# Attention block: four places for the split probability tiles, three for the exponentials, the output operands in 24 KB, and three steps moved

## The chip, the cores and the metric

The kernel runs on one core of one Trainium2 chip. The metric is the time of one execution on the device in microseconds (us). It is given as the median of three runs. A profiled execution is a run of its own, with a time of its own.

## The reference

`x` has the shape (16, 512, 32, 32): 16 images (batches), 512 channels, 1024 positions. For each image, all in float32:

```
xn  = group_norm(x, 32 groups) * gamma + beta
qkv = qkv_w (1536 x 512) @ xn + qkv_b          # q, k, v: 8 heads of 64 channels each
att = softmax(q^T k / 8)                       # 1024 x 1024 for each head
h   = att applied to v                         # 512 x 1024
out = x + proj_w (512 x 512) @ h + proj_b
```

## The kernel before, in words

The kernel keeps close to float32 accuracy with narrow types: most operands are split in a high and a low part (`xn_hi`/`xn_lo`, `v_hi`/`v_lo`, `q_hi`/`q_lo` and so on), and each product is three matmuls, high by high, high by low and low by high.

**Steps and pairs.** One image has 64 steps (8 heads by 8 tiles of 128 query positions), taken two by two: a pair `p` (0 to 31) holds two heads' tiles of the same positions. `K` is the step number over all images, `k` the one inside the image. What one step needs, engine by engine:

1. TensorE (PE): scores, a 128 x 1024 tile in PSUM, for two heads at once (`pair_scores`, L879). There are three places for scores.
2. VectorE (DVE): `row_max` (L457), the negated row maximum.
3. ScalarE (ACT): `exp` (L729), exponential with the row sums, written to `prob`, which has two places (`k % 2`).
4. DVE: `recip` (L462 and L465), the scaled reciprocal of the sums.
5. The high part of the normalised probabilities, float16, into `ps`: `high_even` on ACT for even steps (L735), `high_odd` on GpSimd (POOL) for odd steps (L675).
6. DVE: `low` (L469), the low part, from `prob`, the reciprocal and the high part. Its semaphore `s_pl` frees the place in `prob`.
7. SyncE (SP): `transposes` (L571), one DMA transpose of the 128 x 2048 float16 tile `ps[:, k % 3]` into `pt`, the layout that the product with v needs. `pt` has two places, each for a unit of four steps (two heads by 256 positions); the first transpose of a unit waits until PE has used the unit before last (`s_pv`).
8. PE: `prob_v` (L893), half a unit's product with v into `acc` in one pair and the other half in the next. `acc` has one place. In the even pairs ACT copies it to `on_hi` (`out_high`, L740) and DVE writes `on_lo` (`out_low`, L476); PE waits for `on_lo` before it begins the next unit.

**Rings.** `ps` has three places. `high_even` and `high_odd` begin with `staged_free` (L227), which waits until the transpose that read this place before has landed. As 64 is no multiple of 3, the ring is broken between images: place 0 is used by step 63 and by step 0 of the next image, so that step 0 waits there for the transpose of step 63.

**Chunks.** Each pair also carries one chunk of a projection on PE (`chunk_half`, L851 and L863): of q and k (QK), of v (V) or of the output (PROJ), written to the one PSUM place `mix`. ACT evacuates it to `fl` (`evacuate`, L722). POOL splits it one pair later (`split`: L655/L657 for q and k, L662/L664 for v), or adds the residual for the output (L668, the tile `hs`). PROJ chunks of the previous image lie in the pairs 12 to 15 and 20 to 23. The normalisation of the next image is woven in as well: `bn_stats` on DVE in the pairs 3 to 10, small operations on DVE from pair 11 to 16, the scaling of `xs` on ACT in the pairs 17 to 20 (L796), `xn_hi` on ACT (L803) and `xn_lo` on POOL (`x_low`, L644) in the pairs 20 to 23.

**Order in a pair**, written out by hand for each engine:

- DVE: row_max(K+2), row_max(K+3), recip(K+2), low(K+1), low(K+2), recip(K+3), then in even pairs out_low, then the work for the norm.
- ACT: exp(K+2), high_even(K+2), in even pairs out_high, exp(K+3), evacuate, then xs and xn_hi. exp(K) waits for low(K-2).
- POOL: split of the previous chunk, x_low, high_odd(K+3).
- PE: scores of K+2 and K+3 (after exp(K)), prob_v, chunk.
- SP: residual loads and the store of the previous PROJ chunk (which waits for POOL's addition), then the transposes of K+1 and K+2. At the start of each image SP loads the next image's 2 MB into `xs`.

The first and the last image are written out; the 14 between them are one loop (`Fori`) on each engine.

The change touches `staged_free`, `out_place`, `low`, DVE's, ACT's and SP's batch loops, `high_odd`, `exp`, `high_even` and the PROJ operand of `chunk_half`.

Of the kernel before, what the change touches and what calls it, by code (L numbers as in the profile page):

```python
# [21 lines left out]
F32 = mybir.dt.float32  # L22
# [18 lines left out]
def attention_block(nc, x, gamma, beta, qkv_w, qkv_b, proj_w, proj_b, out):  # L41
# [24 lines left out]
    with ExitStack() as ctx:  # L66
# [10 lines left out]
        ps = sb("ps", [P, RING, 2, T], F16)  # L77
# [9 lines left out]
        prob = sb("prob", [P, 2, T], F32)  # L87
        on_hi = sb("on_hi", [P, 2 * CB * T], F16)
        on_lo = sb("on_lo", [P, 2 * CB * T], F16)
# [99 lines left out]
        def parity(b):  # L189
            return b % 2  # L190
# [40 lines left out]
        def staged_free(engine, b, k):  # L231

            first = isinstance(b, int) and b == 0
            if k >= RING:
                prev, unit = k - RING, UNITS * b + (k - RING) // 4
            elif first:
                return
            else:
                prev = (STEPS - 1, STEPS - 3, STEPS - 2)[k]
                unit = UNITS * b + prev // 4 - UNITS  # L240
            engine.wait_ge(s_pt[prev % 4], 16 * (unit + 1))

        def out_place(par, u):
            return bass.ds(par * (CB * T) + (u // 4 * T + u % 4 * QT), QT)
# [12 lines left out]
        def _(dve):  # L257
# [209 lines left out]
            def low(K, k, highs):  # L467
                dve.wait_ge(s_ph_odd if k % 2 else s_ph_even, highs)
                dve.scalar_tensor_tensor(out=ps[:, k % RING, 1, :], in0=prob[:, k % 2, :], scalar=rcp[:, k % 4:k % 4 + 1],  # L469
                                         in1=ps[:, k % RING, 0, :], op0=ALU.mult,  # L470
# [15 lines left out]
            def batch(b):  # L486
                first, last = isinstance(b, int) and b == 0, isinstance(b, int) and b == B - 1
                norm = None if last else Norm(b + 1)
                for k in range(0, STEPS, 2):
# [8 lines left out]
                    low(K + 1, k + 1, HALF_STEPS * b + k // 2 + 1)  # L498
                    if more:
# [3 lines left out]
                    if p % 2 == 0 and not (first and p < 4):  # L503
                        unit, u = unit_at(b, p - 1)
                        out_low(unit, parity(b if p >= 4 else b + 1), u)
# [23 lines left out]
        def _(sp):  # L529
# [33 lines left out]
            def transposes(b, k):  # L563
# [7 lines left out]
                sp.dma_start_transpose(out=dst, in_=ps[:, k % RING].rearrange("p l t -> p (l t)")).then_inc(s_pt[k % 4], 16)  # L571
# [3 lines left out]
            def batch(b):  # L575
# [4 lines left out]
                for k in range(0, STEPS, 2):  # L580
                    p = k // 2
                    if not first:
# [16 lines left out]
                    transposes(b, k + 1)  # L599
# [24 lines left out]
        def _(pool):  # L624
# [45 lines left out]
            def high_odd(b, k):  # L670
# [4 lines left out]
                pool.tensor_scalar(ps[:, k % RING, 0, :], prob[:, 1, :], rcp[:, k % 4:k % 4 + 1], 1.0,  # L675
# [42 lines left out]
        def _(act):  # L718
# [6 lines left out]
            def exp(K, k, ring_full=True):  # L725
                act.wait_ge(s_max, K + 1)
                if ring_full:
                    act.wait_ge(s_pl, K - 1)
                act.activation(prob[:, k % 2, :], scores[:, k % RING, :], ACT.Exp, bias=nmax[:, k % 4:k % 4 + 1],  # L729
# [273 lines left out]
```

## Time and profile before

| | us |
|---|---|
| median of 3 runs | 3957.12 (3944.55 to 3962.36) |
| the profiled execution | 3961.7 |
| its span | 3959.9 |
| DVE busy | 3245.8 (82%) |
| PE busy | 3161.6 (80%) |
| ACT busy | 2361.3 (60%) |
| POOL busy | 1560.2 (39%) |

The span runs from the first to the last instruction of the program. Busy is the time in which an engine executes; waits on semaphores and the issue of DMAs are not busy. A pair's turn is read from the start of its first `row_max` to that of the next pair. Times in the rows are counted from the start of the span.

### The profile page before, as it was taken

How to read it: one execution, taken by the hardware profiler on the slowest of the kernel's cores; microseconds unless marked ns; L12 is line 12 of the kernel's file. 1: busy time of each engine (PE TensorE's matmuls, PEld its weight loads, DVE VectorE, ACT ScalarE, POOL GpSimd, SP SyncE). 2: the span in 40 equal slices, each digit the busy share in tenths (PEclk: the TensorE clock that was granted, in tenths of full speed). 3: DMA queues.
4: the chain of work that ended last, by engine and by line, in shares of the span. 5: the costliest groups of instructions: out<-in, count | busy, mean ns of one | idle time of the engine just before them, and what ended most of it. 6: DMA issues, size and time to landing. Idle time of an engine off the chain costs nothing.

```text
span 3959.9 us, 78374 instructions
## 1 busy us (share of the span) xinstructions
PE 3161.6 (80%) x26216; PEld 1997.3 (50%) x26216; DVE 3245.8 (82%) x5073; ACT 2361.3 (60%) x3513; POOL 1560.2 (39%) x1483
## 2 busy tenths in 40 slices
PE   4778888887888877888788787887888788787886
PEld 3545455554555545555454454544555455554653
DVE  7888879878797887978879788887988879788884
ACT  4665655656556565666656566565565655656663
POOL 2333343433334333344433434334343333434442
PEclk9999999999999999999999999999999999999998
DMA  2989899898998989989899898988989899998997
GB/s 71 175 149 170 165 165 168 161 167 165 166 161 165 167 167 165 170 157 178 164 166 172 166 164 166 168 169 169 166 163 171 168 161 165 165 170 168 157 192 151
DMA packets 2180403, 648.53 MB, mean 164 GB/s; under 512 B 2136640, under 2 KB 2136640, under 8 KB 2179904
## 3 DMA queue, kind: packets, MB, share of 16 engines
q1 hardware_dynamic: 2179904, 642.41, 87.9%
q8 instruction: 248, 4.06, 0.5%
q14 instruction: 251, 2.06, 0.2%
HBM read 71.84 MB, written 33.55 MB: 27 GB/s over the span
## 4 chain that ended last, share of the span: by engine, by line
DVE 28%; issue 24%; DMA 16%; ACT 13%; PE 11%; POOL 4%; SPq 3%; DVEq 0%; ACTq 0%; POOLq 0%
DMA pt<-ps 16%; DVE ps L469 10%; DVE small L457 9%; ACT prob L729 7%; ACT ps L735 5%; PE mix L863 3%; PE acc L893 3%; PE scores L879 3%; SPq L571 2%; DVE part L462 2%; POOL ps L675 2%; DVE rcp L465 2%; PE mix L851 1%; POOL hs L668 1%; DVE xstat L362 1%
## 5 line engine op out<-in xcount | busy, mean ns | idle before, releaser
L729 ACT ACTIVATE prob<-scores,small 128x1024 f32<-128x1024 f32 x1024 | 1138.6, 1112 | 1017.6 <-DVE small L457 852.6
L469 DVE SCALAR_TENSOR_TENSOR ps<-prob,rcp,ps 128x1024 f16<-128x1024 f32 x1024 | 1383.0, 1361 | 356.7 <-ACT ps L735 239.0
L675 POOL TENSOR_SCALAR ps<-prob,rcp 128x1024 f16<-128x1024 f32 x512 | 572.3, 1118 | 1974.9 <-DVE rcp L465 1677.3
L457 DVE TENSOR_REDUCE small<-scores 128x1 f32<-128x1024 f32 x1024 | 1202.1, 1215 | 101.6 <-PE scores L879 53.2
L893 PE MATMUL acc<-pt,v_hi 128*64 128x256 f16 x8192 | 785.2, 292 | 433.7 <-DVE on_lo L476 405.5
L735 ACT ACTIVATE ps<-prob,rcp 128x1024 f16<-128x1024 f32 x512 | 588.4, 1149 | 470.7 <-DMA pt<-ps 290.5
L893 PEld LDWEIGHTS acc<-pt,v_hi 128*64 128x64 f16 x8192 | 471.2, 116 | 633.8 <-issue 505.2
L893 PE MATMUL acc<-pt,v_lo 128*64 128x256 f16 x4096 | 627.9, 291 | 0.0
L879 PE MATMUL scores<-k_hi,q_hi 64*128 64x512 f32 x2048 | 469.5, 455 | 173.4 <-ACT prob L729 125.6
L879 PE MATMUL scores<-k_hi,q_lo 64*128 64x512 f32 x2048 | 415.5, 401 | 0.0
L722 ACT ACTIVATE fl<-mix,bias,inv 128x512 f32<-128x512 f32 x505 | 389.7, 772 | 43.0 <-PE mix L863 40.4
L879 PE MATMUL scores<-k_lo,q_hi 64*128 64x512 f32 x2048 | 413.7, 400 | 0.0
L879 PEld LDWEIGHTS scores<-k_hi,q_hi 64*128 64x128 f32 x2048 | 196.5, 188 | 396.6 <-issue 200.8
L863 PE MATMUL mix<-xn_hi,wt_hi 128*128 128x512 f16 x1016 | 284.4, 406 | 67.7 <-POOL xn_lo L644 37.2
L893 PEld LDWEIGHTS acc<-pt,v_lo 128*64 128x64 f16 x4096 | 273.1, 118 | 2.5
L863 PE MATMUL mix<-xn_lo,wt_hi 128*128 128x512 f16 x1016 | 273.0, 393 | 0.0
L863 PE MATMUL mix<-xn_hi,wt_lo 128*128 128x512 f16 x1016 | 267.3, 386 | 0.0
L644 POOL TENSOR_TENSOR xn_lo<-xs,xn_hi 128x1024 f16<-128x1024 f32 x64 | 137.9, 2155 | 287.5 <-ACT xn_hi L803 259.4
L462 DVE TENSOR_SCALAR part<-sums 128x1 f32<-128x1 f32 x1024 | 156.5, 153 | 113.7 <-ACT prob L729 17.6
L879 PEld LDWEIGHTS scores<-k_hi,q_lo 64*128 64x128 f32 x2048 | 198.8, 190 | 47.3
L879 PEld LDWEIGHTS scores<-k_lo,q_hi 64*128 64x128 f32 x2048 | 199.8, 191 | 23.5
L729 ACT ACTIVATION_READ_ACCUMULATOR prob<-scores,small 128x1 f32 x1024 | 197.9, 193 | 0.0
(108 smaller groups left out, 3430.5 us busy)
## 6 DMA issues: line engine op xcount, KB each, us to landing
xs<-in_x SPq DMA_DIRECT2D x16, 2048.0 KB, 8.2
hs<-in_x SPq DMA_DIRECT2D x128, 256.0 KB, 3.2
out<-hs SPq DMA_DIRECT2D x128, 256.0 KB, 2.3
pt<-ps SPq DMA_TRANSPOSE x1024, 4.5
pt<-in_L_conv_qkv_w SPq DMA_DIRECT2D x12, 256.0 KB, 2.6
pt<-in_L_conv_proj_w SPq DMA_DIRECT2D x4, 256.0 KB, 2.5
pt<-in_L_conv_gn_gamma SPq DMA_DIRECT2D x1, 256.0 KB, 3.7
pt<-in_L_conv_gn_beta SPq DMA_DIRECT2D x1, 256.0 KB, 4.5
```

The lines of the kernel that those rows point to most:

```text
L457: dve.tensor_reduce(nmax[:, k % 4:k % 4 + 1], scores[:, k % RING, :], AX.X, ALU.max, negate=True).then_inc(s_max, 1)
L462: dve.tensor_scalar(part[:, k % 4:k % 4 + 1], sums[:, k % 4:k % 4 + 1], 1.0 / P_SCALE, None, ALU.mult).then_inc(s_part, 1)
L465: dve.reciprocal(rcp[:, k % 4:k % 4 + 1], part[:, k % 4:k % 4 + 1]).then_inc(s_rcp, 1)
L469: dve.scalar_tensor_tensor(out=ps[:, k % RING, 1, :], in0=prob[:, k % 2, :], scalar=rcp[:, k % 4:k % 4 + 1], in1=ps[:, k % RING, 0, :], op ...
L644: pool.tensor_tensor(xn_lo[:, c, :], xs[:, c, :], xn_hi[:, c, :], ALU.subtract).then_inc(s_xlo, 1)
L675: pool.tensor_scalar(ps[:, k % RING, 0, :], prob[:, 1, :], rcp[:, k % 4:k % 4 + 1], 1.0, ALU.mult, ALU.mult).then_inc(s_ph_odd, 1)
L722: act.activation(flat, mix[:] if bank is None else bank, ACT.Identity, scale=inv[:, t:t + 1], bias=bias[:, t:t + 1]).then_inc(s_ev, 1)
L729: act.activation(prob[:, k % 2, :], scores[:, k % RING, :], ACT.Exp, bias=nmax[:, k % 4:k % 4 + 1], scale=1.0, accum_out=sums[:, k % 4:k % ...
L735: act.activation(ps[:, k % RING, 0, :], prob[:, 0, :], ACT.Copy, scale=rcp[:, k % 4:k % 4 + 1]).then_inc(s_ph_even, 1)
L863: mm = pe.matmul(bank, WTT[w][:, c, t * P:(t + 1) * P], rhs, start=(e == 0), stop=(e == 11))
L879: mm = pe.matmul(scores[:, (k + head) % STEPS % RING, cols], qq[rows, p % 2, tile_], kk[rows, p % 2, cols], start=(n == 0), stop=(n == len ...
L893: mm = pe.matmul(acc[head * HD:(head + 1) * HD, 0, :], v[:, s, d:d + HD], pt[:, u % 2, head, part, s, :], start=(s == 0 and n == 0), stop= ...
```

## The change

Sizes: `ps` has four places in place of `RING` (three); `prob` has three in place of two; `on_hi` and `on_lo` shrink from 2 x 4 x 1024 to 6 x 1024 columns each (24 KB a partition for both): the channel blocks 0 and 1 keep two copies, 2 and 3 have one, and `on_part` finds the columns. `prob_slot` puts step k in place k % 3, but the last step of an image in place 1; `prob_user` says how many steps back the place was last used.

```diff
-        ps = sb("ps", [P, RING, 2, T], F16)
+        ps = sb("ps", [P, 4, 2, T], F16)
-        prob = sb("prob", [P, 2, T], F32)
-        on_hi = sb("on_hi", [P, 2 * CB * T], F16)
-        on_lo = sb("on_lo", [P, 2 * CB * T], F16)
+        prob = sb("prob", [P, RING, T], F32)
+        on_hi = sb("on_hi", [P, 6 * T], F16)
+        on_lo = sb("on_lo", [P, 6 * T], F16)
         def staged_free(engine, b, k):
-            first = isinstance(b, int) and b == 0
-            if k >= RING:
-                prev, unit = k - RING, UNITS * b + (k - RING) // 4
-            elif first:
+            if isinstance(b, int) and b == 0 and k < 4:
                 return
-            else:
-                prev = (STEPS - 1, STEPS - 3, STEPS - 2)[k]
-                unit = UNITS * b + prev // 4 - UNITS
-            engine.wait_ge(s_pt[prev % 4], 16 * (unit + 1))
+            engine.wait_ge(s_pt[k % 4], 16 * (UNITS * b + k // 4))
+        def prob_slot(k):
+            return 1 if k == STEPS - 1 else k % RING
+        def prob_user(k):
+            return {0: 4, 1: 2, STEPS - 1: 2}.get(k, RING)
+        def on_part(par, c, at, size):
+            if c < 2:
+                return bass.ds(par * (2 * T) + (c * T + at), size)
+            return slice((2 + c) * T + at, (2 + c) * T + at + size)
```

DVE's pair: `out_low` goes from behind recip(K+3) to between the two `low`.

```diff
                     low(K + 1, k + 1, HALF_STEPS * b + k // 2 + 1)
+                    if p % 2 == 0 and not (first and p < 4):
+                        unit, u = unit_at(b, p - 1)
+                        out_low(unit, parity(b if p >= 4 else b + 1), u)
                     if more:
                         dve.wait_ge(s_rcp, K + 3)
                         low(K + 2, (k + 2) % STEPS, HALF_STEPS * b + k // 2 + 2)
                         recip(K + 3, (k + 3) % STEPS)
-                    if p % 2 == 0 and not (first and p < 4):
-                        unit, u = unit_at(b, p - 1)
-                        out_low(unit, parity(b if p >= 4 else b + 1), u)
```

ACT's pair: `high_even` goes behind `out_high`; `exp` waits for `s_pl` of the step that used the place last (three back, as a rule, where it was two).

```diff
-                    act.wait_ge(s_pl, K - 1)
-                act.activation(prob[:, k % 2, :], scores[:, k % RING, :], ACT.Exp, bias=nmax[:, k % 4:k % 4 + 1],
+                    act.wait_ge(s_pl, K - prob_user(k) + 1)
+                act.activation(prob[:, prob_slot(k), :], scores[:, k % RING, :], ACT.Exp, bias=nmax[:, k % 4:k % 4 + 1],
...
                     if more:
-                        exp(K + 2, (k + 2) % STEPS)
-                        high_even(b + (k + 2) // STEPS, (k + 2) % STEPS)
+                        exp(K + 2, (k + 2) % STEPS, not (first and k == 0))
                     if p % 2 == 0 and not (first and p < 4):
                         unit, u = unit_at(b, p - 1)
                         out_high(unit, parity(b if p >= 4 else b + 1), u)
                     if more:
+                        high_even(b + (k + 2) // STEPS, (k + 2) % STEPS)
                         exp(K + 3, (k + 3) % STEPS)
```

SP's pair: the transpose of step K+1 is issued ahead of the residual loads and the store, and not behind them.

```diff
                 for k in range(0, STEPS, 2):
                     p = k // 2
+                    transposes(b, k + 1)
                     if not first:
                         if p in (9, 18):
...
                             store(b - 1, slot(b, p - 1)[2])
-                    transposes(b, k + 1)
                     if k + 2 < STEPS:
                         transposes(b, k + 2)
```

## Rows read from the trace of the kernel before

**Rows 1.** The page: busy us (share) x instructions, DMA packets, and a DMA queue.
```profile
PE 3161.6 (80%) x26216; PEld 1997.3 (50%) x26216; DVE 3245.8 (82%) x5073; ACT 2361.3 (60%) x3513; POOL 1560.2 (39%) x1483
DMA packets 2180403, 648.53 MB, mean 164 GB/s; under 512 B 2136640, under 2 KB 2136640, under 8 KB 2179904
q1 hardware_dynamic: 2179904, 642.41, 87.9%
```

**Rows 2.** Busy time by stretch: one image; pairs 2 to 13; columns as headed.
```profile
core 0: us, PE busy (x) PEld busy (x) DVE busy (x) ACT busy (x) POOL busy (x), PEclk, DMA share, GB/s
2010.50:2250.20 239.70, 195.50 (x1638) 123.87 (x1638) 200.70 (x307) 146.06 (x216) 97.08 (x93) 0.95 0.91 168
2034.00:2110.00 76.00, 68.30 (x606) 44.40 (x604) 68.77 (x110) 48.28 (x73) 32.83 (x34) 0.98 1.02 171
```

**Rows 3.** DVE's waits in that image (2010.54 to 2250.22): us, times, longest.
```profile
DVE ps L469 <- ACT ps L735: 12.9, 6, 6.1
DVE ps L469 <- POOL ps L675: 6.7, 4, 1.9
DVE small L457 <- issue: 3.6, 1, 3.6
DVE small L457 <- PE scores L879: 2.0, 3, 0.9
```

**Rows 4.** Timeline between two images: start, duration, what, [idle before <- releaser].
```profile
2252.99 1.27 DVE L469 SCALAR_TENSOR_TENSOR ps<-prob,rcp,ps 128x1024 f16<-128x1024 f32 x1
2260.56 1.28 DVE L469 SCALAR_TENSOR_TENSOR ps<-prob,rcp,ps 128x1024 f16<-128x1024 f32 x1 [6.30 <-ACT ps L735]
2265.64 1.23 DVE L457 TENSOR_REDUCE small<-scores 128x1 f32<-128x1024 f32 x1 [3.54 <-issue]
...
2259.38 1.15 ACT L735 ACTIVATE ps<-prob,rcp 128x1024 f16<-128x1024 f32 x1 [6.69 <-DMA pt<-ps]
...
2257.82 0.49 PE L879 MATMUL scores<-k_hi,q_hi 64*128 64x512 f32 x2 [3.48 <-issue]
2259.44 0.64 PE L879 MATMUL scores<-k_hi,q_lo 64*128 64x512 f32 x2
```

**Rows 5.** Timeline of pair 20, ACT and PE.
```profile
2166.45 1.15 ACT L735 ACTIVATE ps<-prob,rcp 128x1024 f16<-128x1024 f32 x1 [2.71 <-DMA pt<-ps]
...
2161.71 0.41 PE L893 MATMUL acc<-pt,v_hi 128*64 128x256 f16 x4 [2.14 <-DVE on_lo L476]
```

**Rows 6.** Timeline of pair 22 and the start of the next, DVE, ACT and POOL.
```profile
2197.94 3.47 DVE L469 SCALAR_TENSOR_TENSOR ps<-prob,rcp,ps 128x1024 f16<-128x1024 f32 x2 [1.33 <-POOL ps L675]
2206.46 3.47 DVE L469 SCALAR_TENSOR_TENSOR ps<-prob,rcp,ps 128x1024 f16<-128x1024 f32 x2 [1.78 <-POOL ps L675]
...
2200.31 1.12 ACT L729 ACTIVATE prob<-scores,small 128x1024 f32<-128x1024 f32 x1 [2.46 <-DVE ps L469]
2202.08 1.05 ACT L803 ACTIVATE xn_hi<-xs 128x1024 f16<-128x1024 f32 x1
...
2203.21 2.12 POOL L644 TENSOR_TENSOR xn_lo<-xs,xn_hi 128x1024 f16<-128x1024 f32 x1 [4.07 <-ACT xn_hi L803]
2205.31 1.12 POOL L675 TENSOR_SCALAR ps<-prob,rcp 128x1024 f16<-128x1024 f32 x1
2206.39 1.27 POOL L668 TENSOR_TENSOR hs<-fl,hs 128x512 f32<-128x512 f32 x1
```

**Rows 7.** Timeline of pair 26, DVE and POOL.
```profile
2217.08 2.35 DVE L457 TENSOR_REDUCE small<-scores 128x1 f32<-128x1024 f32 x2 [0.55 <-PE scores L879]
2219.84 2.65 DVE L469 SCALAR_TENSOR_TENSOR ps<-prob,rcp,ps 128x1024 f16<-128x1024 f32 x2
...
2218.78 1.27 POOL L657 TENSOR_TENSOR k_lo<-fl,k_hi 128x512 fp32r<-128x512 f32 x1
```

**Rows 8.** Groups by line, of `low` and `out_low`; `low` again, ns min/median/max.
```profile
L469 DVE SCALAR_TENSOR_TENSOR ps<-prob,rcp,ps 128x1024 f16<-128x1024 f32 x1024 | 1383.0, 1361 | 356.7 <-ACT ps L735 239.0
L476 DVE SCALAR_TENSOR_TENSOR on_lo<-acc,on_hi 128x256 f32 (+1 forms) x256 | 108.1, 422 | 30.5 <-ACT on_hi L740 9.2 <-issue 8.2
L469 DVE SCALAR_TENSOR_TENSOR ps<-prob,rcp,ps x1024: 1262/1284/2306, 95.7 to 3914.6; 128x1024 f16<-128x1024 f32 x171
```

More of the change, by code:

```diff
@@ L231, in staged_free @@
         def staged_free(engine, b, k):
-            first = isinstance(b, int) and b == 0
-            if k >= RING:
-                prev, unit = k - RING, UNITS * b + (k - RING) // 4
-            elif first:
+            if isinstance(b, int) and b == 0 and k < 4:
                 return
-            else:
-                prev = (STEPS - 1, STEPS - 3, STEPS - 2)[k]
-                unit = UNITS * b + prev // 4 - UNITS
-            engine.wait_ge(s_pt[prev % 4], 16 * (unit + 1))
+            engine.wait_ge(s_pt[k % 4], 16 * (UNITS * b + k // 4))
[7 more added lines that the diff above has]
+            return slice((2 + c) * T + at, (2 + c) * T + at + size)
         def out_place(par, u):
-            return bass.ds(par * (CB * T) + (u // 4 * T + u % 4 * QT), QT)
+            return on_part(par, u // 4, u % 4 * QT, QT)
         def unit_at(b, p):
@@ L468, in low @@
                 dve.wait_ge(s_ph_odd if k % 2 else s_ph_even, highs)
-                dve.scalar_tensor_tensor(out=ps[:, k % RING, 1, :], in0=prob[:, k % 2, :], scalar=rcp[:, k % 4:k % 4 + 1],
-                                         in1=ps[:, k % RING, 0, :], op0=ALU.mult,
+                dve.scalar_tensor_tensor(out=ps[:, k % 4, 1, :], in0=prob[:, prob_slot(k), :], scalar=rcp[:, k % 4:k % 4 + 1],
+                                         in1=ps[:, k % 4, 0, :], op0=ALU.mult,
                                          op1=ALU.subtract).then_inc(s_pl, 1)
@@ L570, in transposes @@
                 dst = pt[:, k // 4 % 2, head].rearrange("p l s t -> p (l s) t")[:, :, tt * P:(tt + 1) * P]
-                sp.dma_start_transpose(out=dst, in_=ps[:, k % RING].rearrange("p l t -> p (l t)")).then_inc(s_pt[k % 4], 16)
+                sp.dma_start_transpose(out=dst, in_=ps[:, k % 4].rearrange("p l t -> p (l t)")).then_inc(s_pt[k % 4], 16)
             transposes(0, 0)
@@ L674, in high_odd @@
                 hold(pool)
-                pool.tensor_scalar(ps[:, k % RING, 0, :], prob[:, 1, :], rcp[:, k % 4:k % 4 + 1], 1.0,
+                pool.tensor_scalar(ps[:, k % 4, 0, :], prob[:, prob_slot(k), :], rcp[:, k % 4:k % 4 + 1], 1.0,
                                    ALU.mult, ALU.mult).then_inc(s_ph_odd, 1)
@@ L734, in high_even @@
                 act.wait_ge(s_rcp, STEPS * b + k + 1)
-                act.activation(ps[:, k % RING, 0, :], prob[:, 0, :], ACT.Copy,
+                act.activation(ps[:, k % 4, 0, :], prob[:, prob_slot(k), :], ACT.Copy,
                                scale=rcp[:, k % 4:k % 4 + 1]).then_inc(s_ph_even, 1)
@@ L861, in chunk_half @@
                     else:
-                        rhs = ON[a][:, bass.ds(par * (CB * T) + (c * T + h * HALF), HALF)]
+                        rhs = ON[a][:, on_part(par, c, h * HALF, HALF)]
                     mm = pe.matmul(bank, WTT[w][:, c, t * P:(t + 1) * P], rhs, start=(e == 0), stop=(e == 11))
```

## The prediction

> **What bounds the kernel now.** I read the shares first. DVE is busy 3245.8 us and PE 3161.6 us of 3959.9; ACT has 60% and POOL 39% [rows 1]. Two engines near 80% and none near 100% mean that either time is lost in waits between engines, or different stages have different limits. So I took one image by itself: it lasts 239.7 us, DVE is busy in 200.7 of them and idle in 39.0 [rows 2]. In the dense stretch (the pairs 2 to 13) DVE is busy 68.77 of 76.00 us, and there the pairs follow one another as fast as DVE can go through its list. DVE is the engine to beat: what counts is its idle time, and the waits inside it.
>
> DVE's named waits in that image are few and large [rows 3]: 12.9 us in 6 waits for the even high part (ACT), 6.7 us in 4 waits for the odd one (POOL), 2.0 us in 3 waits for PE's scores, and 3.6 us that nothing in the profile explains. Together 25.2 of the 39.0 us; the remaining 13.8 us are gaps of 0.03 to 0.14 us beside about 300 instructions, which the change does not touch.
>
> I then followed each to its source.
> - The longest lies between two images [rows 4]. `low` ends at 2252.99 + 1.27 = 2254.26, and the next one begins at 2260.56, after 6.30 us of idling for ACT. ACT itself had idled 6.69 us until a transpose landed: the broken ring of `ps`, step 0 behind the transpose of step 63. Then DVE's next row_max comes 3.54 us after the rest, released by nothing ("issue"). It stands at the loop's back edge, and PE has the same, 3.48 us.
> - The next is in pair 20: ACT idles 2.71 us for a transpose [rows 5], 2.32 us of which arrive at DVE. The other four ring waits share 12.9 - 6.3 - 2.3 = 4.3 us.
> - The four POOL waits are in the pairs 21 to 24, where POOL has `x_low` to do. There the chain is closed on itself [rows 6]: `low` ends, exp begins at 2200.31 having waited 2.46 us for it, xn_hi begins at 2202.08, `x_low` runs from 2203.21 for 2.12, high_odd from 2205.31 for 1.12, and the next two `low` begin at 2206.46. From `low` to `low` it is 2206.46 - 2197.94 = 8.52 us, against the 2219.84 + 2.65 - 2217.08 = 5.41 us from row_max to the end of the second `low` in pair 26 [rows 7], which one recip and half the time an `out_low` make a pair of about 6.
> - PE's scores come late where PE had waited for `on_lo` before it could begin the next unit, 2.14 us in one case [rows 5].
>
> **The change, part by part.** No instruction is added or removed, so DVE's 200.7 us stay except for what it spends blocked.
>
> *Four places in `ps`.* Step 0 of an image now waits for the transpose of step 60 of the image before, four back. ACT can begin as soon as the reciprocal is there, which DVE has made just before 2252.99, and `low` of step 0 runs behind the other `low`, from 2254.35 on. DVE then reaches the loop's end some 6 us earlier. Next in line are the back edge (3.54 us, unchanged, now from about 2256.1 to 2259.7) and PE's scores, whose last matmul group ends at 2259.44 + 0.64 = 2260.08 [rows 4]. PE does not come earlier: it paid its own back edge up to 2257.82 and none of that hangs on ACT. So row_max begins at 2260.1 instead of 2265.64: 5.5 us. Behind it comes SP: the transpose of step 0 opens a unit and waits for `prob_v` of the unit before last, which PE reaches only after these scores; the 2 MB load follows, and the transposes of steps 1 and 2 land behind that load. With four places it is steps 5 and 6 that need them, and I give 0.3 us back for that: **5.2 us**. Bounds: 6.3 us (the whole wait) and, if the load holds the transposes up in full, 2.5 us.
>
> In pair 20 the 2.32 us wait goes, but PE's scores are next there. They would be 2 us late, had `on_lo` not moved up (below); I take **1.9** (0 to 2.3). Of the four small ring waits, 4.3 us, one more place covers one step (3.2 us where a pair takes about 6.4); part of them lies just behind the 2 MB load and is already counted in the 0.3. I take **2.5** (0 to 4.3).
>
> *Three places in `prob`.* exp(K+3) no longer waits for low(K+1). In most pairs that wait is short, and DVE is the bound anyway, so it brings nothing there. In the pairs 21 to 24 it opens the chain. What remains is a loop over two pairs: from exp (2200.31) to the end of the next two `low` (2206.46 + 3.47 = 2209.93) 9.62 us, in which nothing changes; then the reciprocal, 0.43; one row_max, 1.22; the even exp with its read, 1.34; ACT's wait for the reciprocal and high_even, 0.48 + 1.15; and the next odd exp can begin. With `out_low`, 0.42, that is 14.7 us for two pairs, 7.3 a pair against 8.52. Four pairs: 4 x 1.2 = **4.8 us**. From above the bound is 6.7 us of waits plus four blocks of 1.0 us, 10.7; from below 2, if POOL's blocks fall worse.
>
> *`out_low` and `out_high` in mid-pair.* `on_lo` is finished by one `low` and one recip, about 1.28 + 0.43 = 1.7 us, earlier, so that PE may begin the next unit earlier; it waited 2.14 us for that in the case of rows 5. Of DVE's 2.0 us of waits for scores I take **1.3** (0 to 2.0). ACT's `out_high`, 0.36 us, goes into the 0.48 us in which ACT waits for the reciprocal, so high_even isn't later. Its price if that cover fails: `out_high` waits for PE's `prob_v`, high_even stands behind it, and `low` behind that. After the scores DVE and ACT need 1.22 + 1.34 = 2.56 us for the row_max and the exp, and PE's 24 matmuls of `prob_v` at 0.41 us for four [rows 5] no more than 2.5, so I put it at nothing. On DVE the 0.42 us of `out_low` are only moved. Behind recip(K+3) it filled time that POOL's work made DVE wait anyway in some pairs; between the two `low` it fills at most 0.1 us. I set 0 and keep -0.4 us in eight pairs, 3 us an image, as the other end.
>
> *The store behind the first transpose.* The transpose of an odd step no longer waits for POOL's residual addition. With it SP also moves two residual loads past it. PE waits for transposes seldom, and the store's own landing is needed only two pairs later, for the same place in `hs`: 0 (bounds -0.5 to 0.5).
>
> *The output operands.* The single copies of the blocks 2 and 3 are written from pair 20 on with columns below 512, and the PROJ chunks of the pairs 20 to 23 read those from 512 up. No wait is added; addresses cost nothing.
>
> **The sum.** 5.2 + 1.9 + 2.5 + 4.8 + 1.3 = 15.7 us an image, in 15 images (15 boundaries; the last image prepares no next one): 236 us. From the profiled execution, 3961.7 - 236 = 3726; the runs' median lies 4.6 us below that execution: **3721 us**.
>
> **A rule weighed.** DVE's `low` takes 1.28 us at the median and up to 2.31 [rows 8]. Two of them take 3.47 [rows 6] instead of 2.65 [rows 7]: the first of them begins at 2206.46, with POOL's residual addition running from 2206.39 to 2207.66. It ends as though it had begun when POOL was done. The Trainium skill, page "SBUF — State Buffer", section "Who interferes with whom", says that a DVE instruction with two SBUF inputs and a GpSimd one that reads SBUF take the same port as a lock, for a whole instruction, and the loser stands still; by that rule, the trace agrees. It speaks against the change: what makes DVE wait less for POOL lets more `low` begin inside POOL's work.
>
> **The rivals.**
> 1. *The boundary gives its gain back.* The 2 MB load and the late transposes behind it hold the next image's first steps. For it: transposes wait there for PE and for the load already, and DVE's first row_max cannot come before 2260.1. Against: one more place is 3.2 us of slack. Boundary 2.5 instead of 5.2 and no gain in the small waits: 5.2 x 15 = 78 us less, 3799.
> 2. *The transposes' DMA is the next bound.* The queue's share is 87.9% already [rows 1]. But this share reaches 1.02 in the dense stretch at 171 GB/s [rows 2], so it is not bounded by 1. If 171 GB/s were the ceiling, 648.53 MB need 3793 us; less the 4.6: 3788.
> 3. *The lock takes it all; slower.* Each `low` that begins inside POOL's work costs up to 2.306 - 1.284 = 1.02 us more [rows 8]. Today the mean is 0.077 above the median over 1024, 79 us, or 77 such blocks. If DVE, now closer behind POOL, met it in nearly all 512 odd steps, that is (512 - 77) x 1.02 = 444 us against 236: 3721 + 444 = 4165. It decides the sign from 231 more blocks on. Against: in pair 26, the pair of the tightest kind, `low` begins at 2219.84 while POOL works to 2220.05 [rows 7], and the two still take 2.65; POOL would also start earlier, since high_odd waits for a transpose there too.
> 4. *The change does nothing*, because the ring waits are really waits for a transpose that would be late with any number of places: about 3955. The landing that ended the 6.69 us was that of the step directly before, so I hold this for nearly excluded.
>
> **How the numbers follow.** The forecast, 3721 with its own range 3670 to 3775, gets 0.70; rival 1 0.12, rival 2 0.08, rival 3 0.05, rival 4 0.02, and 0.03 for more than the sum gives. A measurement of this kernel tells about 0.5%, 20 us, from no change. All but rivals 3 and 4 are faster by more than that; with a part of rival 3 in mind, too small to turn the sign, I say faster 0.90, same 0.04, slower 0.06. The range reaches up past rivals 1 and 2 and down to the upper bounds of the terms taken in part: 3660 to 3815.
>
> **What would show it.** In the profile after: the 6.30 and 6.69 us waits are gone and the back edge's 3.5 us stay; "DVE ps <- ACT ps" falls from 239 us to under 60; ACT's exp no longer waits for `low`; `low` to `low` in the pairs 21 to 24 is near 7.3 us; DVE's busy time stays within 40 us of 3245.8 and its share is near 87%. The mean of `low` well above 1361 ns would be rival 3. New waits of ACT or POOL for a transpose in the pairs 1 to 4 would be rival 1. A wait of `out_high` for PE would show the ACT order as wrong. DMA waits spread evenly over all pairs would be rival 2.

## The result, and the profile after

The changed kernel takes 3647.65 us (median of 4 runs, 3644.42 to 3651.47); the kernel before, beside it, 3952.6 us. The ratio is 0.9228, 95% interval 0.9202 to 0.9253. The direction was forecast, the size was not: 305 us instead of 236, and the time lies below the range (3660 to 3815).

The page of the changed kernel, busy time by engine, and the transposes' queue; then one image (the ninth, as in [rows 2]) and DVE's waits in it:

```profile
PE 3122.1 (86%) x26216; PEld 1988.1 (55%) x26216; DVE 3210.1 (88%) x5073; ACT 2337.9 (64%) x3513; POOL 1607.0 (44%) x1483
q1 hardware_dynamic: 2179904, 642.41, 95.8%
...
core 0: us, PE busy (x) PEld busy (x) DVE busy (x) ACT busy (x) POOL busy (x), PEclk, DMA share, GB/s
1847.30:2070.30 223.00, 196.32 (x1636) 123.83 (x1638) 197.28 (x307) 144.66 (x216) 101.74 (x94) 0.94 0.98 181
...
DVE ps L477 <- POOL ps L683: 5.7, 3, 2.3
DVE small L465 <- issue: 5.5, 2, 5.2
DVE small L465 <- PE scores L887: 4.2, 3, 1.9
DVE ps L477 <- ACT ps L743: 0.9, 1, 0.9
```

Against [rows 2, 3]: the image is 16.7 us shorter here. The ring's waits fell from 12.9 to 0.9 us. DVE's busy time fell by 3.4 us too, which no wait explains, and the sum of the named waits that went, 25.2 - 16.3 = 8.9 us, is much less than the image gained. Something else on DVE became shorter.

The boundary between two images, to hold against [rows 4]. Timelines of DVE, ACT and PE:

```profile
1851.38 1.28 DVE L477 SCALAR_TENSOR_TENSOR ps<-prob,rcp,ps 128x1024 f16<-128x1024 f32 x1
1858.22 1.23 DVE L465 TENSOR_REDUCE small<-scores 128x1 f32<-128x1024 f32 x1 [5.20 <-issue]
...
1850.19 1.15 ACT L743 ACTIVATE ps<-prob,rcp 128x1024 f16<-128x1024 f32 x1 [0.42 <-DVE rcp L473]
...
1855.04 0.50 PE L887 MATMUL scores<-k_hi,q_hi 64*128 64x512 f32 x2 [2.61 <-issue]
1856.45 0.64 PE L887 MATMUL scores<-k_hi,q_lo 64*128 64x512 f32 x2
```

ACT's high_even of step 0 waits 0.42 us for the reciprocal in place of 6.69 for a transpose, and `low` follows at once. But DVE then stands still for 5.20 us at the back edge, where it was 3.54, although PE's scores are done at 1857.09. The gain there is about 5 us. The longer stand is in all 13 back edges of the traces: 3.3 to 3.9 us before, 4.4 to 5.5 after. ACT, POOL and DVE each have one. Before, ACT's branch came 2.3 us ahead of DVE's and ACT went on just as DVE's stand began; after, it comes 0.4 to 1.3 us ahead and the stands overlap. Here all three go on within 0.05 us of one another, at 1858.12 to 1858.16. That they hold one another up would explain it, but no run tests it.

Where the 20.2 us an image went. The table is worked out from the traces: it takes the starts of each pair's first row_max, differences averaged over 14 images, us:

```
pairs      before   after   gain   forecast
31, 0-4     51.07   47.09    4.0   5.2
5-11        46.80   43.76    3.0   }
12-17       49.61   46.33    3.3   } 3.8 for all of these
18, 19      12.11   11.81    0.3   }
26-30       32.82   29.62    3.2   }
20           7.75    5.77    2.0   1.9
21-25       41.87   37.45    4.4   4.8
sum        242.03  221.83   20.2   15.7
```

The pairs of this table, and all pairs whose times are given below, are counted by their row maxima: pair p begins with the row maxima of steps 2p and 2p + 1, and is one more than the `p` of the code that holds them. [Rows 6] lies in the pairs 24 and 25 of this count.

The named places came near the forecast, 10.4 us against 11.9. The surplus lies in the ordinary pairs, 9.8 us against 3.8. There a pair with an output (7, 9) went from 6.83 to 6.31 us in every image. One without (6, 8, 10) went from 6.43 to 6.17 on average; before, most took 6.21 and the rest up to 7.3, and with four places in `ps` alone (below) all take 6.2, so that this part is small ring waits. These are DVE's instructions from the first `low` of such a pair to the next row_max, before:

```profile
2069.43 2.65 DVE L469 SCALAR_TENSOR_TENSOR ps<-prob,rcp,ps 128x1024 f16<-128x1024 f32 x2
2072.15 0.15 DVE L462 TENSOR_SCALAR part<-sums 128x1 f32<-128x1 f32 x1
2072.34 0.16 DVE L465 RECIPROCAL rcp<-part 128x1 f32<-128x1 f32 x1
2072.57 0.42 DVE L476 SCALAR_TENSOR_TENSOR on_lo<-acc,on_hi 128x256 f32 x1
2072.91 0.68 DVE L362 BATCH_NORM_STATS2 xstat<-xs 128x6 f32<-128x512 f32 x1
2073.51 1.21 DVE L457 TENSOR_REDUCE small<-scores 128x1 f32<-128x1024 f32 x1
```

and after:

```profile
1901.96 1.27 DVE L477 SCALAR_TENSOR_TENSOR ps<-prob,rcp,ps 128x1024 f16<-128x1024 f32 x1
1903.14 0.42 DVE L484 SCALAR_TENSOR_TENSOR on_lo<-acc,on_hi 128x256 f32 x1
1903.47 1.28 DVE L477 SCALAR_TENSOR_TENSOR ps<-prob,rcp,ps 128x1024 f16<-128x1024 f32 x1
1904.66 0.15 DVE L470 TENSOR_SCALAR part<-sums 128x1 f32<-128x1 f32 x1
1904.85 0.17 DVE L473 RECIPROCAL rcp<-part 128x1 f32<-128x1 f32 x1
1904.93 0.67 DVE L370 BATCH_NORM_STATS2 xstat<-xs 128x6 f32<-128x512 f32 x1
1905.52 1.21 DVE L465 TENSOR_REDUCE small<-scores 128x1 f32<-128x1024 f32 x1
```

The same instructions with the same durations take 2073.51 - 2069.43 = 4.08 us before and 1905.52 - 1901.96 = 3.56 after. Read the ends: before, the scaling begins at 2072.15, behind the end of the second `low` at 2072.08, and `on_lo` begins 0.07 after the reciprocal. After, `on_lo` begins at 1903.14, when `low` ends only at 1903.23; the second `low` begins 0.09 before `on_lo` ends, and the scaling 0.09 before that `low` ends. An instruction whose inputs are there begins some 0.08 us before the recorded end of the one ahead.

The three gaps have two causes, and neither is a penalty for having waited.

- The second `low` and the scaling wait for ACT. In both traces they nearly always begin at the later of two moments: 0.08 us before the end of the one ahead, or 0.03 us after the end of ACT's instruction that they need. Above, ACT's read of the sums ends at 2072.12 and the scaling begins at 2072.15. Starts in between occur too: 96 scalings of the kernel before, whose sums came 0.08 to 0.11 us before the end of `low`, began 0.04 to 0.08 us before that end.
- `on_lo` does not wait for its input, `on_hi`, which had been there for 1.5 us. The trace also has the register instructions with which DVE's sequencer works out the address of `on_lo`: behind the reciprocal of 0.16 us the last of them ends at 2072.52, and `on_lo` begins at 2072.57. In 196 of 254 cases `on_lo` begins 0.05 us after it. Behind a `low` of 1.27 us the same instructions are done 0.9 us or more ahead. In the first and the last image, which are written out, there are none, and all 30 `on_lo` that follow a reciprocal there overlap it by 0.08.

Summed over all DVE instructions of a trace, gaps under 0.15 us fell from 177 to 127 us, and overlaps grew from 170 to 232: 112 us together, which is also why the busy time fell. I call this the hand-off.

The two traces can be added up whole. DVE's waits of 0.15 us and more fell from 495 to 264 us, by 231; the hand-off gave 112; and DVE's instructions took 26 us more in all (`low` 57 more, the operations on 128 x 4 elements 26 less). 231 + 112 - 26 = 317 us, which is the difference of the spans, 3959.9 - 3642.7. So the long waits gave nearly the 236 us of the sum, and what it lacked are the other two terms.

### The profile page after: what moved, and what is told of

It is laid out like the page before. It is cut to its first block, busy times and chain, and to the rows that moved or that the text cites. A ratio compares the mean times of both kernels' runs of the same rounds, so it can differ in the third digit from the quotient of the medians.

```text
span 3642.7 us, 78023 instructions
## 1 busy us (share of the span) xinstructions
PE 3122.1 (86%) x26216; PEld 1988.1 (55%) x26216; DVE 3210.1 (88%) x5073; ACT 2337.9 (64%) x3513; POOL 1607.0 (44%) x1483
## 4 chain that ended last, share of the span: by engine, by line
DVE 37%; issue 28%; SPq 9%; PE 9%; ACT 9%; DMA 4%; POOL 3%; POOLq 0%; DVEq 0%; ACTq 0%
DVE ps L477 15%; DVE small L465 11%; SPq L579 8%; ACT prob L737 5%; DMA pt<-ps 4%; PE mix L871 3%; PE scores L887 3%; ACT ps L743 3%; DVE part L470 2%; PE acc L901 2%; DVE rcp L473 2%; DVE on_lo L484 2%; DVE xstat L410 1%; POOL ps L683 1%; POOL xn_lo L652 1%
## 5 line engine op out<-in xcount | busy, mean ns | idle before, releaser
L477 DVE SCALAR_TENSOR_TENSOR ps<-prob,rcp,ps 128x1024 f16<-128x1024 f32 x1024 | 1443.0, 1417 | 124.7 <-POOL ps L683 89.4
L887 PE MATMUL scores<-k_hi,q_hi 64*128 64x512 f32 x2048 | 480.0, 465 | 256.5 <-ACT prob L737 220.5
L901 PEld LDWEIGHTS acc<-pt,v_hi 128*64 128x64 f16 x8192 | 457.9, 116 | 344.2 <-issue 294.8
L901 PE MATMUL acc<-pt,v_lo 128*64 128x256 f16 x4096 | 610.5, 287 | 0.0
L887 PE MATMUL scores<-k_hi,q_lo 64*128 64x512 f32 x2048 | 427.1, 412 | 0.0
L887 PE MATMUL scores<-k_lo,q_hi 64*128 64x512 f32 x2048 | 425.8, 411 | 0.0
L871 PE MATMUL mix<-xn_hi,wt_hi 128*128 128x512 f16 x1016 | 272.5, 392 | 51.9 <-POOL xn_lo L652 33.2
L901 PEld LDWEIGHTS acc<-pt,v_lo 128*64 128x64 f16 x4096 | 262.4, 117 | 3.9
L676 POOL TENSOR_TENSOR hs<-fl,hs 128x512 f32<-128x512 f32 x128 | 185.7, 1451 | 157.9 <-DMA hs<-in_x 125.1
L652 POOL TENSOR_TENSOR xn_lo<-xs,xn_hi 128x1024 f16<-128x1024 f32 x64 | 149.7, 2340 | 195.4 <-ACT xn_hi L811 169.7
```

What stands on the lines that cost most here:

```text
L477: dve.scalar_tensor_tensor(out=ps[:, k % 4, 1, :], in0=prob[:, prob_slot(k), :], scalar=rcp[:, k % 4:k % 4 + 1], in1=ps[:, k % 4, 0, :], o ...
L652: pool.tensor_tensor(xn_lo[:, c, :], xs[:, c, :], xn_hi[:, c, :], ALU.subtract).then_inc(s_xlo, 1)
L871: mm = pe.matmul(bank, WTT[w][:, c, t * P:(t + 1) * P], rhs, start=(e == 0), stop=(e == 11))
L887: mm = pe.matmul(scores[:, (k + head) % STEPS % RING, cols], qq[rows, p % 2, tile_], kk[rows, p % 2, cols], start=(n == 0), stop=(n == len ...
L901: mm = pe.matmul(acc[head * HD:(head + 1) * HD, 0, :], v[:, s, d:d + HD], pt[:, u % 2, head, part, s, :], start=(s == 0 and n == 0), stop= ...
```

## The experiments

### The four parts alone

Each run is the kernel before with one part; the smaller output operands go with the first.

> The kernel before with one part alone: four places in ps (and the output operands in 24 KB, which make room for it). The account of the prediction (named waits only): the 6.3 us wait between two images and the small ring waits go, 5.2 + 2.5 + up to 1.9 us an image, so 115 to 145 us less than before, and the ordinary pairs keep their 6.83 us with an output and 6.2 to 6.4 without. Hand-off theory (each DVE instruction that no longer waits for its input starts about 0.18 us earlier against the one ahead of it): the same here, since the order of ACT and DVE is unchanged; it says 130 to 150. If the ring waits only turn into other waits: under 80.

> The kernel before with one part alone: three places in prob. Named waits only: the chain over the pairs 21 to 24 opens, 4.8 us an image, 72 us less, and nothing in the other pairs. Hand-off theory: in the pairs without output exp(K+3) no longer ends just after low(K+2), so the sum's scaling follows without a gap; 0.1 to 0.2 us in each of 16 pairs besides, 100 to 120 us less. If the chain is held by the ring of ps as well: under 40.

> The kernel before with one part alone: out_high and out_low in mid-pair (ACT's and DVE's order). Named waits only: PE's scores come earlier, 1.3 us an image, 20 us less. Hand-off theory: in each pair with an output the gaps of 0.10, 0.08 and 0.07 us on DVE turn into overlaps of 0.08, about 0.35 to 0.5 us in 16 pairs, 80 to 120 us less; but with two places in prob the exp(K+3) still waits for low(K+1), so part may be missing. Slower is possible if on_lo moves low(K+2) back by its whole 0.42: 16 x 0.42 x 15 = 100 us more.

> The kernel before with one part alone: the odd step's transpose issued ahead of the residual loads and the store. Both theories: within 8 us of before. If POOL's residual addition did hold up transposes that DVE's ring waited for: 20 to 40 us less; if the later store delays residual loads and these POOL: more than before.

| part alone | median us | ratio to before, interval |
|---|---|---|
| four places in `ps` | 3846.59 | 0.9717 (0.9694 to 0.9740) |
| three places in `prob` | 3930.23 | 0.9918 (0.9889 to 0.9947) |
| outputs in mid-pair | 3917.64 | 0.9891 (0.9865 to 0.9917) |
| store behind the transpose | 3952.85 | 0.9981 (0.9966 to 0.9996) |

The kernel before took 3961.43 us beside them. The gains are 115, 31, 44 and 9 us, 199 in all; the change brought 305. The first is at the lower end of what the named waits gave (115 to 145) and below the hand-off's 130 to 150. `prob` alone misses both theories; it is where the third guess of its expectation put it, the chain held by the ring of `ps` as well (under 40). The outputs in mid-pair miss both: 20 and 80 to 120 were expected. The store alone, 9 us, is at the edge of the 8 that both allowed. DVE's largest waits over the whole trace, outputs in mid-pair alone and `prob` alone:

```profile
DVE ps L483 <- ACT ps L749: 281.6, 159, 7.7
DVE ps L483 <- POOL ps L689: 106.3, 61, 1.9
```
```profile
DVE ps L483 <- ACT ps L749: 279.7, 152, 7.8
DVE ps L483 <- POOL ps L689: 56.2, 43, 1.9
```

Before, the first was 239.0 us [rows 8]. In both kernels DVE went faster through its list and met the ring of three sooner: 41 to 43 us of what was gained came back as waits for `ps`. With outputs in mid-pair the hand-off is already nearly in full: gaps under 0.15 us are at 125 us and overlaps at 221, against 127 and 232 in the changed kernel. With `prob` alone the waits for POOL fell from 97 to 56 us, the chain that it opened.

### One part left out

The changed kernel without one part each:

> The changed kernel with three places in ps again, all else changed. The four parts one by one gave 115 + 31 + 44 + 9 = 199 us, the change 305. Interaction theory (the ring's waits eat what the other parts free): ps matters more here than alone, so 150 to 200 us above the changed kernel. Additive theory: 115 above.

> The changed kernel with two places in prob again. Interaction theory: the chain of the pairs 21 to 24 is worth 4.4 us an image and the hand-offs of the pairs without output 0.15 each, and nothing else absorbs them now: 80 to 110 us above the changed kernel. Additive theory: 31 above.

> The changed kernel with out_high and out_low in their old places (both engines). Hand-off theory: 0.5 us in each of 16 pairs with an output, and PE's later scores: 90 to 140 us above the changed kernel, with DVE's gaps under 0.15 us back near 160 us. Additive theory: 44 above. The prediction's own term: 20 above.

> The changed kernel with the odd step's transpose behind the residual loads and the store, as before. Prediction's term: within 8 us. Interaction theory: now that the transposes' queue has a share of 96%, a held-up transpose costs more than alone (9 us): 10 to 40 us above the changed kernel.

> The changed kernel with out_low alone back in its old place on DVE; out_high stays ahead of high_even on ACT. It splits the 111 us that both orders together are worth. If the gain is DVE's own order (low(K+2) no longer follows high_even by 0.10 us, on_lo and the sum's scaling follow without a gap, and PE gets acc sooner): 70 to 110 us above the changed kernel. If it is ACT's order (out_high in the time in which ACT waits for the reciprocal, so that exp(K+3) begins 0.27 us sooner): under 30 above.

```diff
 # mid_act: DVE's pair only
-                    if p % 2 == 0 and not (first and p < 4):
-                        unit, u = unit_at(b, p - 1)
-                        out_low(unit, parity(b if p >= 4 else b + 1), u)
                     if more:
                         dve.wait_ge(s_rcp, K + 3)
                         low(K + 2, (k + 2) % STEPS, HALF_STEPS * b + k // 2 + 2)
                         recip(K + 3, (k + 3) % STEPS)
+                    if p % 2 == 0 and not (first and p < 4):
+                        unit, u = unit_at(b, p - 1)
+                        out_low(unit, parity(b if p >= 4 else b + 1), u)
```

| left out | median us | above the change | the part alone gave |
|---|---|---|---|
| four places in `ps` | 3829.31 | 182 | 115 |
| three places in `prob` | 3748.97 | 101 | 31 |
| outputs in mid-pair, both engines | 3758.33 | 111 | 44 |
| outputs in mid-pair, DVE alone | 3743.12 | 95 | |
| store behind the transpose | 3637.74 | -10 | 9 |

The kernel before took 3960 us beside these runs and 3952.6 beside the change, so differences between the two sets are good to about 10 us. Each of the first three parts is worth more among the others than by itself, as the interaction theory said. 111 us hang on the place of the outputs, for which the prediction's sum had 1.3 x 15 = 20, and 95 of them on DVE's own order. In the trace without it, gaps under 0.15 us are 42 us more than in the change, overlaps 56 less, and DVE's waits for PE's scores, the back edges left out, 90 us where they were 56. These are 132 us; `low` spent 41 us less, being blocked less. So the hand-off (98 us) and PE's earlier scores (34 us) both have a share, the hand-off the larger.

The store is the one part that costs: without it 3637.74, ratio 0.9170 (0.9146 to 0.9193), clear of the change's 0.9228, against a forecast of 10 to 40 us the other way. Alone it had gained 9 us. The two profiled spans differ by 2.5 us only, and I did not find out why the sign turns; it stays open.

### The hand-off by itself

Here only DVE's order changes, in pairs in which neither PE nor `acc` is touched.

> The changed kernel with the store in its old place (3638 us), and bn_stats of the pairs without an output (four of the eight, pairs 3, 5, 7, 9 in the code) moved from the pair's end to between the two low. Nothing of PE's or of acc is touched. Hand-off theory: those pairs have 0.10 us of idling ahead of the second low, which comes 0.01 to 0.03 us after high_even; with the 0.67 us of bn_stats there it becomes an overlap of 0.08, so each falls from 6.16 to about 5.98 us, 11 us in all. PE theory (the surplus came from acc being free sooner, and DVE's order is neutral): the pairs stay at 6.16 and the time at 3638; slower if high_odd's start, now 0.67 us later against low, makes POOL late.

```diff
+                    if norm and p % 2 and 3 <= p < 11:
+                        norm.stats(p - 3)
                     if more:
                         dve.wait_ge(s_rcp, K + 3)
                         low(K + 2, (k + 2) % STEPS, HALF_STEPS * b + k // 2 + 2)
```

It took 3649.4 us, 12 more than 3637.74 where 11 less were expected. But the pair did what was expected of it: in all 14 images the pairs 6, 8 and 10, without an output, fell from 6.16 to 6.00 us (forecast 5.98). The pairs 7 and 9, which follow them, rose from 6.31 to 6.56, and pair 11 to 6.69; pair 4, beside the load's hold, rose from 7.48 to 7.90. DVE and POOL in one of those:

```profile
1677.44 1.50 DVE L477 SCALAR_TENSOR_TENSOR ps<-prob,rcp,ps 128x1024 f16<-128x1024 f32 x1
1678.87 0.41 DVE L484 SCALAR_TENSOR_TENSOR on_lo<-acc,on_hi 128x256 f32 x1
...
1676.71 1.15 POOL L674 TENSOR_TENSOR v_lo<-fl,v_hi 128x512 f16<-128x512 f32 x1
```

With bn_stats gone from between them, the reciprocal and the next `low` are 0.6 us closer, so that `low` begins at 1677.44 while POOL subtracts until 1677.86, and takes 1.50 us where it took 1.27. This is the port lock of the prediction's weighed rule. The hand-off is shown at its place; what it gives is taken by the lock next to it.

### The load, and POOL's order

The changed kernel has a new slow place, pair 3 (9.58 us, 6.40 in the kernel before). DVE, ACT and POOL there, and SP:

```profile
1875.26 1.60 DVE L477 SCALAR_TENSOR_TENSOR ps<-prob,rcp,ps 128x1024 f16<-128x1024 f32 x1 [2.31 <-POOL ps L683]
...
1875.80 1.15 ACT L743 ACTIVATE ps<-prob,rcp 128x1024 f16<-128x1024 f32 x1 [2.97 <-DMA pt<-ps]
...
1874.10 1.12 POOL L683 TENSOR_SCALAR ps<-prob,rcp 128x1024 f16<-128x1024 f32 x1 [6.76 <-DMA pt<-ps]
...
1863.14 0.41 SPq L540 DMA_DIRECT2D xs<-in_x  x1
1863.90 18.38 SPq L579 DMA_TRANSPOSE pt<-ps  x5
```

This is rival 1's mechanism: the 2 MB load at 1863.14, five transposes behind it whose issue takes 18.38 us, and both high parts waiting for one of them to land. The next runs keep the store in its old place (3637.74 us).

> The changed kernel with the store in its old place, and the 2 MB load of the next image's x moved from the start of an image into pair 24 of the image before. Rival 1's mechanism (transposes behind the load hold the first steps of an image) says: pair 3 falls from about 9 us to 6.2, pairs 4 and 0 by 1 together, and pair 24 or 25 gains at most 1: 35 to 60 us less than with the store in its old place (3638). If the hold is PE's and SP's order and not the load: within 10 us of 3638.

> The changed kernel with the store in its old place, and POOL's high_odd ahead of x_low in the pairs 20 to 23. If what is left of the chain in the pairs 21 to 25 (37.5 us for five) is high_odd behind x_low: 4 to 6 us an image less, 60 to 90 us below 3638. If the port lock rules there (x_low, 2.1 us, then runs beside both low, each of which is blocked for up to 1 to 2 us): between 30 less and 30 more.

> Both of these together. If each has its own place in the image: the sum of the two gains over 3638, within 15 us. If both only hand the time on to PE's scores or the transposes' queue: no better than the better one alone.

> The kernel with both (3603 us), and the 2 MB load cut in four of 512 KB, one behind each x_low, in the pairs 21 to 24. The late load only moved the hold: pairs 3 and 4 gave 3.9 us an image and the pairs 21 to 31 took 3 back. If it is the length of one load ahead of a transpose in the queue (6 us at once): four of 1.5 us fit in the slack of those pairs, 25 to 45 us less. If it is the sum of bytes: the same 3603 within 10.

```diff
 # late_load: SP, in pair 24, between the two transposes; none at the image's start
+                    if p == 24 and more_x:
+                        sp.wait_ge(s_xlo, CB * (b + 2))
+                        load_x(b + 2)
 # pool_first: POOL, x_low goes behind high_odd
                     elif not last:
                         high_odd(b + 1, k + 3 - STEPS)
+                    if not last and 20 <= p < 20 + CB:
+                        x_low(b + 1, p - 20)
 # quarters: SP, one part of the load in each of the pairs 21 to 24
+                    if 21 <= p < 25 and more_x:
+                        sp.wait_ge(s_xlo, CB * (b + 1) + p - 20)
+                        load_part(b + 2, p - 21)
```

| | median us | against |
|---|---|---|
| load in the code's pair 24 | 3628.23 | 3637.74: -10 |
| high_odd ahead of x_low | 3630.62 | 3637.74: -7 |
| both | 3602.81 | 3637.74: -35 |
| both, load in quarters | 3634.86 | 3602.81: +32 |

With the load moved, the pairs 3 and 4 fell from 16.35 to 12.48 us an image, and the pairs 26 to 30 rose from 29.33 to 31.81. The hold is the load's and goes where the load goes. From the move 35 to 60 us were expected; the 10 measured are not clear of noise (ratios 0.9160, interval 0.9140 to 0.9181, and 0.9170, 0.9146 to 0.9193). POOL's order cut pair 22 from 10.41 to 7.45 us, and pair 25 rose from 7.42 to 9.60, since the last x_low stands later there and PE's chunk needs it: PE waits 4.92 us for it in one such pair, and 73 us over the trace in place of 41. 60 to 90 us were expected and 7 came, not clear of noise either (0.9171, 0.9146 to 0.9196). Together the two gave 35 us, clear of it, and twice the sum of what each showed alone.

Cutting the load in four, which was to give 25 to 45 us, was wrong by its sign (0.9182 against 0.9101): the length of one load is not what costs. Four smaller loads in four pairs cost more than one; by what, I did not find out.

### The small operations and the lock

> The kernel with both (late load, POOL's high_odd first; 3603 us), and all of the norm's work on DVE moved between the two low, where POOL is idle. Lock theory: the small operations of the pairs 14 to 17 (7.7, 7.6, 9.0 us and 8.1) no longer stand still behind high_odd and the residual addition; 1 to 1.5 us less in each, 60 to 90 us less in all. Rival (the next low then begins inside POOL's addition and is blocked instead): 0 to 30 less.

> The two before together (norm's work in mid-pair and the load in quarters). Lock theory and length theory both right: 3603 less 85 to 135. If only one holds: its gain alone.

> The kernel norm_mid (3557 us) with bn_stats back at the end of its pairs (3 to 10) and only the small operations of the norm, pairs 11 to 16, between the two low. The lock account: bn_stats at the pair's end keeps the next low out of POOL's work and is worth 1.7 us an image there (the pairs 5 to 11 fall from 45.5 to 43.7 us), while the pairs 12 to 17 keep their gain of 5.6: 3530, 20 to 30 below norm_mid. If bn_stats in mid-pair had been neutral: 3557.

```diff
 # norm_mid: behind out_low, ahead of low(K+2), in place of the pair's end
+                    if norm:
+                        if 3 <= p < 11:
+                            norm.stats(p - 3)
+                        if p == 11:
+                            norm.channel_means()
+                        ...
 # small_mid: the same without the two lines of stats, which stay at the pair's end
```

In the changed kernel the norm's small operations stand at the end of the pairs, beside POOL. DVE and POOL there:

```profile
1965.62 0.16 DVE L408 TENSOR_TENSOR xstat<-xstat 128x4 f32<-128x4 f32 x1
1965.82 1.02 DVE L410 TENSOR_SCALAR xstat<-xstat 128x4 f32<-128x4 f32 x1
1966.87 0.16 DVE L412 TENSOR_TENSOR xstat<-xstat 128x4 f32<-128x4 f32 x1
...
1965.69 1.12 POOL L683 TENSOR_SCALAR ps<-prob,rcp 128x1024 f16<-128x1024 f32 x1 [1.55 <-DVE rcp L473]
```

The operation of L410 on 128 x 4 elements begins inside POOL's instruction (1965.69 to 1966.81) and takes 1.02 us, until POOL has ended; the neighbours, which begin before POOL's and after it, take 0.16. In mid-pair, in the kernel small_mid, POOL has nothing to do, and L410 takes 0.17:

```profile
1677.59 0.15 DVE L406 TENSOR_TENSOR xstat<-xstat 128x4 f32<-128x4 f32 x1
1677.77 0.16 DVE L408 TENSOR_TENSOR xstat<-xstat 128x4 f32<-128x4 f32 x1
1677.97 0.17 DVE L410 TENSOR_SCALAR xstat<-xstat 128x4 f32<-128x4 f32 x1
1678.17 0.16 DVE L412 TENSOR_TENSOR xstat<-xstat 128x4 f32<-128x4 f32 x1
```

| | median us | ratio to before, interval |
|---|---|---|
| all of the norm's work in mid-pair | 3556.88 | 0.8985 (0.8970 to 0.9000) |
| that, load in quarters | 3585.45 | 0.9047 (0.9031 to 0.9062) |
| small operations alone in mid-pair | 3526.70 | 0.8906 (0.8891 to 0.8922) |

With all of the norm's work moved the pairs 12 to 17 went from 45.7 us an image, in the kernel with both, to 40.1, but the pairs 5 to 11 rose from 43.7 to 45.5. So the gain was 46 us, between the 60 to 90 of the lock account and the rival's 0 to 30. With bn_stats put back the pairs 5 to 11 are at 43.7 again: the lock account forecast 3530 and the run gave 3526.70. Of the 352 operations on 128 x 4 elements 138 took over 0.4 us in the kernel with both, and 6 in small_mid; above 0.16 us each, that is 106 us against 6. This is the fastest kernel of the study, 434 us under the 3960.78 us of the kernel before beside it, and 121 under the changed one. The quarters lost again, 29 us; with the norm's work in mid-pair as well, 85 to 135 us under the kernel with both were expected and 17 came.

## Why the prediction was right or wrong

- **DVE as the engine to beat, and the closed list of waits: half right.** The engine is right. The sentence that failed is "the remaining 13.8 us are gaps of 0.03 to 0.14 us ..., which the change does not touch", together with the 0 for the moved `out_low` ("on DVE the 0.42 us of `out_low` are only moved ... it fills at most 0.1 us"). Each gap of 0.07 to 0.10 us is also a lost overlap of 0.08, and the changed order removes three of them in each pair with an output: 6.83 to 6.31 us. One of the three is DVE's own work on the address of `on_lo`, for which the prediction had "addresses cost nothing". The term put at 0 measured 112 us in the trace. Its own range for mid-pair ended at 2.0 us an image in gain; leaving the order out costs 111 us, 7.4 an image.
- **The boundary, 5.2: right in mechanism, 4.0 measured** over the pairs 31 to 4, with the small ring waits there that the prediction counted elsewhere. Wrong was "3.54 us, unchanged": the back edge takes 5.20 us of DVE here, and over the 13 edges 62 us in place of 47. What the load would hold up was put at 0.3; pair 3 shows 3.2 us more than before, while pair 2 is 2.4 shorter. Rival 1 was thus at work at a smaller price.
- **Pair 20, 1.9: 2.0 measured. The pairs 21 to 24, 4.8: 4.1 measured.** By the count of the table they are the pairs 22 to 25; the table's 4.4 has pair 21 too. The loop over two pairs is there: a long pair (10.75 us) is followed by a short one (5.75). These two take 16.5 us and the next two 14.9, against the 14.7 forecast; the lock is in the first two, below.
- **Small ring waits, 2.5: nearly all went.** DVE's waits for ACT's high part fell by 12.0 us in the image of [rows 3], and from 239 to 23 us in the trace.
- **PE's scores, 1.3: not seen.** DVE's waits for them, the back edges left out, are 53 us before and 56 after. The order is worth something all the same: without it they are 90.
- **The store, 0: nearly right.** It costs 10 us in company, 0.7 an image; the bounds were -0.5 to 0.5.
- **The lock (rival 3): present, not decisive.** `low` rose from 1361 to 1417 ns on average, 57 us over 1024 of them; the rival needed 236. In each of 14 images one `low` took 3.16 to 3.17 us (median of all 1277 ns), where the longest had been 2.31. (A blocked `low` ends 1.08 us after POOL's instruction, as in [rows 6], not a full 1.28 as the prediction has it.) The longest one is the second of these two, blocked by an x_low that had not been beside it before:

```profile
2005.38 5.37 DVE L477 SCALAR_TENSOR_TENSOR ps<-prob,rcp,ps 128x1024 f16<-128x1024 f32 x2 [1.86 <-POOL ps L683]
...
2007.54 2.12 POOL L652 TENSOR_TENSOR xn_lo<-xs,xn_hi 128x1024 f16<-128x1024 f32 x1 [0.96 <-ACT xn_hi L811]
```

- **The DMA ceiling (rival 2): refuted.** I had taken 171 GB/s as its price; the image above runs at 181, and the kernel small_mid at 191 over 1000 us.
- **What the sum did not have at all** is that its parts multiply: parts behind one ring give it their gain back until the ring is widened. 199 us apart, 305 together.

## What to carry to other kernels

On an engine that is busy 80% or more, add up the gaps of less than 0.15 us, and to each the overlap that an instruction with its inputs ready would have had (0.08 us on DVE here). A gap can be a late input or the engine's own work on a dynamic address behind a very short instruction. Independent work put between the two gives gap and overlap back. Place such work where the engine that shares a port with it idles, and look at the next instruction that uses that port: moving work away from between them can cost as much. Parts of a change that end in the same ring of buffers can't be judged alone; test each by leaving it out of the whole.

## What the runs showed of the hardware

- DVE: an instruction with its inputs ready began about 0.08 us before the recorded end of the one ahead; `low` and the scaling, when their input was late, 0.03 us after the end of ACT's instruction.
- `on_lo`, with a dynamic address, began 0.05 us after the last register instruction for that address in 196 of 254 cases, behind a reciprocal of 0.16 us; behind a `low` of 1.27 us those instructions were done 0.9 us or more ahead.
- A DVE operation on 128 x 4 elements took 0.15 to 0.17 us with POOL idle and 1.02 beside a POOL instruction of 1.12, until that one had ended.
- At the loop's back edge DVE stood still for 3.3 to 3.9 us in the kernel before and 4.4 to 5.5 in the changed one, where ACT's stand overlaps it; PE for 3.5 us at the edge shown before and 2.6 at the one after.
- A load cut in four in the queue of the transposes, one part in each of four pairs, was dearer than one load of the same 2 MB, by 32 and by 29 us.
